# Attention passes of a graph network: turned differences between the second and third sums, all additions after the rate

## The chip, the cores and the metric

The kernel runs on one core of one Trainium2 chip. The metric is device time in microseconds of the whole program; the median of three runs before the change is 5711.46 us (5708.42 to 5717.8).

## What is computed

Four graph layers follow each other on 6250 nodes with 256 channels and 106250 edges sorted by receiver. Each takes a layer norm and a relu of x and adds its result to x. The change touches only the third and the fourth, which are attention layers (called the second and the third layer here, counted from zero; g2 and g3 in the code). The fourth one, cut to what matters:

```python
xl = (x @ W).reshape(n, H, C)                       # 8 heads of 32 channels
logits = leaky_relu(a_src[src] + a_dst[dst], 0.2)   # third layer: + a_edge of each edge
seg_max = segment_max(logits, dst)                  # per receiver
ex = exp(logits - seg_max[dst])
alpha = ex / segment_sum(ex, dst)[dst]
out = segment_sum(xl[src] * alpha[:, :, None], dst) + bias
```

## The kernel before

The edges stand in 880 steps of 128, sorted by receiver; a block is 16 steps, so a pass of `gat` has 55 blocks, done once for each of the two attention layers. Blocks go round in threes over three sets of buffers (`triples`). Each engine has its own program, written out by hand, and the engines meet at semaphores. In block t:

- GpSimd gathers the sender's rows of each step from memory (L1872, sixteen indirect DMAs). The gathers of block t run one block ahead. Ahead of steps 0, 5, 9 and 14 the queue stops at a semaphore, given by the dict `behind` in `gather`: step 9 waits for `q1` of t - 1, which says that the second four sums of block t - 2 are made; step 14 waits for `dt` of t, which says that the turned differences of block t - 1 are made.
- VectorE makes the scores of a block (`score`, L2009 to L2013) when all its rows have landed. Then follow, for the block before, the weighing of the rows (`weigh`, L2084, two halves). Body t then has: one-hot receivers of the next block (`transpose_hot`, L2000); the running maxima within lines of 128 edges (`within`, to L2032); the additions of the first four sums of block t - 1 to the accumulator in SBUF (`add`, L2097 and L2100); the maxima between lines (`between`, L2039 to L2056); four more additions; differences to the maximum (`differ`, L2068 to L2076); the `rate` (L2061) by which the accumulator of a receiver that spans blocks is rescaled; the last eight additions; the rescale (L2111); the scores of block t + 1; the weighing of block t.
- TensorE in body t makes the sums of block t - 1: four groups of four steps, each step a product of the one-hot selection with the weighed rows (`sums`, L1903 and L1906). There are two PSUM buffers, so the third group waits until the first four additions are done, and the last group for the second four. After the fourth group come `factors` (L1920), which needs the rate, and `back` (L1928, in the third layer also L1927), which turns the differences and signals `dt`. Then `spread` (L1889) and `turn` (L1913) for block t + 1.
- ScalarE takes the exponential for the rate (L1974), then, after `dt`, the exponentials of the differences (L1980, L1981), and makes the one-hot selections in two halves (L1962, L1967), each when the sums that read its buffer are made (`summed`, by the list `quarter`).
- SP loads indices, receivers, lines and heads, blocks ahead.

The order on VectorE and TensorE is that of their bodies, quoted in the code below. The order on GpSimd is one queue.

Of the kernel before, what the change touches and what calls it, by code (L numbers as in the profile page):

```python
# [149 lines left out]
def reach(eng, sem, value):  # L150

    if not isinstance(value, int) or value > 0:
        eng.wait_ge(sem, value)
# [1608 lines left out]
def gat(nc, k, tag, edge, own):  # L1762
# [8 lines left out]


    names = ["ix0", "ix1", "ix2", "ln0", "ln1", "ln2", "hd0", "hd1", "hd2", "ae0", "ae1", "ae2", "bc",
             "init", "oh", "z", "zt", "loc", "q0", "q1", "q2", "lev", "arg", "rt", "al", "rs", "d", "dt", "w",
             "msg", "sel", "acc", "c", "v", "mx", "go", "sp"]
    es, s = scope(nc, [tag + n for n in names], [(tag + f"ga{b}", k.gathered.pop()) for b in range(3)])
    with es:
        S = {n: s[tag + n] for n in names + ["ga0", "ga1", "ga2"]}
# [6 lines left out]
        def sb(name, shape, dt=F32):  # L1785
            return es.enter_context(nc.sbuf_tensor(tag + name, shape, dt))
# [13 lines left out]
        z = sb("z", [P, H, U])  # L1800
# [3 lines left out]
        loc = sb("loc", [HU, P])  # L1804
# [9 lines left out]
        arg = sb("arg", [P, HQ])  # L1814
        al = sb("al", [P, HQ])
# [6 lines left out]
        psA = pt("psA", [P, 2, 3, 512])  # L1822
        block = es.enter_context(nc.Block())
        ix, lns, hds, aes, gas = ([S[n + str(b)] for b in range(3)] for n in ("ix", "ln", "hd", "ae", "ga"))
        quarter = [(S["q0"], 1), (S["q1"], 1), (S["q2"], 1), (S["dt"], 2)]
        scores, turned, others, factor = slice(3 * P, 4 * P), slice(0, P), slice(P, 2 * P), slice(3 * P, 3 * P + H)
        full = 16 * U
        pen, pref, suf = slice(0, P), slice(P + 1, 2 * P + 1), slice(2 * P + 1, 3 * P + 1)
# [34 lines left out]
        @block.gpsimd  # L1863
        def _(g):
            def gather(t, b, i):
                g.wait_ge(ix[b], i * 16 + 16)
                behind = {0: (S["dt"], t - 1), 5: (S["zt"], t), 9: (S["q1"], t - 1), 14: (S["dt"], t)}
                for u in range(U):
                    if u in behind:
                        reach(g, *behind[u])  # L1870
                        g.sem_inc(S["go"], 1)
                    g.indirect_dma_start(rows[b][:, u, 0:TW], None, k.sender_rows,  # L1872
                                         bass.IndirectOffsetOnAxis(ap=idx[b][:, u:u + 1], axis=0)
                                         ).then_inc(gas[b], 16)

            triples(g, NB, gather)

        @block.tensor
        def _(pe):
            def tiles_of(t):  # L1880
                return nc.values_load_multi_w_load_instructions(
                    k.node_of[0:1, ds(t * KP, U)], engines=[PE], min_val=0, max_val=NT - 1,
                    skip_runtime_bounds_check_because="made in prepare() from counts of at most NT - 1")[1]

            def spread(t, at):
                pe.wait_ge(S["oh"], t + 1)
                reach(pe, S["z"], t)
                for u in range(U):
                    ins = nc.tensor.matmul(psE[:, u * 3 * H:(u + 1) * 3 * H], oneT[:, u * P:(u + 1) * P],  # L1889
                                           wide(k.recv[:, ds(at[u], 1), :]), start=True, stop=True)  # L1890
                ins.then_inc(S["sp"], 1)

            def sums(t, b, q):
                half = q // 2
                if q % 2 == 0:
                    pe.wait_ge(S["msg"], t * 2 + (half + 1))
                    pe.wait_ge(S["sel"], t * 2 + (half + 1))
                reach(pe, S["acc"], t * U + Q * (q - 1))
                to = psA[:, q % 2]
                for n in range(Q):  # L1900
                    u = q * Q + n
                    if n == 3:
                        ins = nc.tensor.matmul(to[:, 2, 0:RW], sel[:, u, :], rows[b][:, u, :], start=True, stop=True)  # L1903
                        continue
                    for o in range(2):
                        ins = nc.tensor.matmul(to[:, o, n * HALF:(n + 1) * HALF], sel[:, u, :],  # L1906
                                               rows[b][:, u, o * HALF:(o + 1) * HALF], start=True, stop=True)
                return ins

            def turn(t):  # L1910
                pe.wait_ge(S["z"], t + 1)
                reach(pe, S["loc"], t)
                nc.tensor.transpose(psE[:, scores], z[:, :, :].rearrange("p h u -> p (h u)"), k.ident[:, :]  # L1913
                                    ).then_inc(S["zt"], 1)

            def factors(t, b, i):
                pe.wait_ge(S["rt"], t + 1)
                reach(pe, S["rs"], t)
                pe.wait_ge(hds[b], i * 16 + 16)
                nc.tensor.matmul(psT[:, factor], hd[b][:, 2 * HQ * K:2 * HQ * K + P],  # L1920
                                 ratio[:, :, :].rearrange("p q h -> p (q h)"), start=True, stop=True)

            def back(t):
                pe.wait_ge(S["d"], t + 1)
                reach(pe, S["msg"], t * 2)
                if own:
                    nc.tensor.transpose(psT[:, others], me[:, :], k.ident[:, :])  # L1927
                nc.tensor.transpose(psT[:, turned], df[:, :], k.ident[:, :]).then_inc(S["dt"], 1)  # L1928

            def body(t, b, i):  # L1930
                before = (b - 1) % 3
                first = isinstance(t, int) and t == 0
                last_one = isinstance(t, int) and t == NB - 1
                if not last_one:
                    at = tiles_of(t + 1)
                if first:
                    turn(0)
                else:
                    sums(t - 1, before, 0).then_inc(S["q0"], 1)
                    sums(t - 1, before, 1).then_inc(S["q1"], 1)  # L1940
                    sums(t - 1, before, 2).then_inc(S["q2"], 1)
                    sums(t - 1, before, 3)
                factors(t, b, i)
                back(t)
                if not last_one:
                    spread(t + 1, at)
                    turn(t + 1)

            pe.wait_ge(S["init"], 7)
            spread(0, tiles_of(0))  # L1950
            triples(pe, NB, body)
            for q in range(4):
                sums(NB - 1, (NB - 1) % 3, q).then_inc(quarter[q][0], 1)
# [34 lines left out]
        def _(v):  # L1988
# [99 lines left out]
            def add(t, at, q):  # L2088

                summed(v, t, q)  # L2090
                of = psA[:, q % 2]
                for n in range(Q):
                    u = q * Q + n
                    ready = known(v, t * U + u if u else t + 1)
                    to = wide(k.acc[:, ds(at[u], 1), :])
                    if n == 3:
                        ins = nc.vector.tensor_tensor(to, to, of[:, 2, 0:RW], ALU.add)  # L2097
                    else:
                        to = to.rearrange("p (o d) -> p o d", o=2)
                        ins = nc.vector.tensor_tensor(to, to, of[:, 0:2, n * HALF:(n + 1) * HALF], ALU.add)  # L2100
                    if u:
                        ins._wait_ge(S["acc"], ready)
                    else:
                        ins._wait_ge(S["rs"], ready)
                    ins.then_inc(S["acc"], 1)
# [13 lines left out]
            def body(t, b, i):  # L2119
                first = isinstance(t, int) and t == 0  # L2120
                last_one = isinstance(t, int) and t == NB - 1
                after, more = (b + 1) % 3, i + (b + 1) // 3
                if first:
                    transpose_hot(0, 0, 0)
                    score(0, 0, 0)
                else:
                    at = tiles_of(t - 1)
                if not last_one:
                    transpose_hot(t + 1, after, more)
                within(t, b, i)  # L2130
                if not first:
                    add(t - 1, at, 0)
                between(t, b, i)
                if not first:
                    add(t - 1, at, 1)
                differ(t, b, i)
                rate(t, b, i)
                if first:
                    v.sem_inc(S["rs"], 1)
                else:  # L2140
                    add(t - 1, at, 2)
                    add(t - 1, at, 3)
                    rescale(t, at)
                if not last_one:
                    score(t + 1, after, more)
                weigh(t, b, i)

            triples(v, NB, body)
            at = tiles_of(NB - 1)
# [298 lines left out]
```

## Time and profile before

| | us |
|---|---|
| median of three runs | 5711.46 |
| the profiled execution | 5706.35 |
| its span, first to last instruction | 5704.6 |
| TensorE matmul busy | 4025.2 (71%) |
| VectorE busy | 3971.7 (70%) |
| GpSimd busy | 3423.3 (60%) |
| ScalarE busy | 3009.2 (53%) |
| one attention pass, first to last gather | 3043.9 to 4168.3 |

The shares are means over stages with different limits; the change is to be read in the two attention passes alone. There the time of a block, from one weighing to the next, is the number to follow. Idle time of an engine is given with what ended it: "DMA" means that data landed, "issue" that the profile names no releaser, which is also what a wait in the queue's own program looks like.

### The profile page before, as it was taken

How to read it: one execution, taken by the hardware profiler on the slowest of the kernel's cores; microseconds unless marked ns; L12 is line 12 of the kernel's file. 1: busy time of each engine (PE TensorE's matmuls, PEld its weight loads, DVE VectorE, ACT ScalarE, POOL GpSimd, SP SyncE). 2: the span in 40 equal slices, each digit the busy share in tenths (PEclk: the TensorE clock that was granted, in tenths of full speed). 3: DMA queues.
4: the chain of work that ended last, by engine and by line, in shares of the span. 5: the costliest groups of instructions: out<-in, count | busy, mean ns of one | idle time of the engine just before them, and what ended most of it. 6: DMA issues, size and time to landing. Idle time of an engine off the chain costs nothing. (4 is left out here: it accounts for less than half of the span.)

```text
span 5704.6 us, 88020 instructions
## 1 busy us (share of the span) xinstructions
PE 4025.2 (71%) x21347; PEld 3118.0 (55%) x21348; DVE 3971.7 (70%) x8914; ACT 3009.2 (53%) x8448; POOL 3423.3 (60%) x3592
## 2 busy tenths in 40 slices
PE   4799999999867666666665555555576455556656
PEld 3577777777655555555554455444443455555552
DVE  4788888888754333333365888888876788888887
ACT  5799999999626444444444333333344333333331
POOL 2566666666304777777714777777710777777760
PEclk9899999999978888888877777777787677777777
DMA  8433333333204544445424455555511555555542
GB/s 271 102 94 93 94 93 95 93 93 93 74 27 127 135 134 136 134 134 135 123 88 136 144 144 144 143 145 145 145 33 62 144 143 143 144 143 143 143 116 94
DMA packets 693374, 687.48 MB, mean 121 GB/s; under 512 B 458792, under 2 KB 561755, under 8 KB 691471
## 3 DMA queue, kind: packets, MB, share of 16 engines
q0 software_dynamic: 173552, 491.76, 29.6%
q1 hardware_dynamic: 378451, 164.47, 11.5%
q10 hardware_dynamic: 141276, 30.14, 2.6%
q8 instruction: 41, 0.67, 0.0%
q14 instruction: 54, 0.44, 0.0%
HBM read 627.87 MB, written 57.66 MB: 120 GB/s over the span
## 5 line engine op out<-in xcount | busy, mean ns | idle before, releaser
L1872 POOL DMA_INDIRECT g3rows<-sender_rows,g3idx x880 | 840.8, 955 | 528.1 <-issue 267.4
L878 POOL DMA_INDIRECT g1rows<-rows,g1idx x880 | 831.8, 945 | 540.6 <-DMA g1idx<-src_of 272.8
L1109 POOL DMA_INDIRECT c0rows<-rows,c0idx x880 | 860.5, 978 | 483.1 <-issue 343.9
L1872 POOL DMA_INDIRECT g2rows<-sender_rows,g2idx x880 | 843.5, 958 | 410.7 <-issue 281.0
L1138 ACT ACTIVATE c0z<-c0rows,c0sh 128x128 f32<-128x128 f32 x2640 | 792.4, 388 | 0.0
L999 DVE TENSOR_TENSOR acc<-acc,g1psA 128x258 f32 x660 | 279.9, 424 | 720.8 <-PE g1psA L904 566.5
L907 PE MATMUL g1psA<-g1rows,g1sel 128*128 128x129 f32 x2640 | 472.3, 347 | 359.4 <-DMA g1rows<-rows,g1idx 322.3
L907 PEld LDWEIGHTS g1psA<-g1rows,g1sel 128*128 128x128 f32 x2640 | 452.8, 257 | 402.5 <-issue 353.7
L1906 PE MATMUL g3psA<-g3rows,g3sel 128*128 128x136 f32 x2640 | 443.0, 328 | 154.3 <-DVE g3rows L2084 102.5
L1906 PE MATMUL g2psA<-g2rows,g2sel 128*128 128x132 f32 x2640 | 439.5, 328 | 154.6 <-DVE g2rows L2084 102.4
L1230 PE MATMUL c0psA<-c0prod,c0selk 128*128 128x256 f32 x1760 | 547.0, 392 | 1.9 <-DVE acc L1316 1.9
L1906 PEld LDWEIGHTS g3psA<-g3rows,g3sel 128*128 128x128 f32 x2640 | 410.8, 231 | 229.5 <-issue 109.4
L1906 PEld LDWEIGHTS g2psA<-g2rows,g2sel 128*128 128x128 f32 x2640 | 409.1, 235 | 227.2 <-issue 109.3
L1233 PE MATMUL c0psA<-c0prod,c0sel 128*128 128x256 f32 x1760 | 523.9, 379 | 0.0
L1316 DVE TENSOR_TENSOR acc<-acc,c0psA 128x256 f32 x880 | 369.4, 420 | 167.2 <-PE c0psA L1233 148.3
L1230 PEld LDWEIGHTS c0psA<-c0prod,c0selk 128*128 128x128 f32 x1760 | 316.7, 190 | 109.4 <-issue 72.5
L932 ACT ACTIVATE g1fT<-g1psF 128x512 f32<-128x512 f32 x104 | 62.1, 598 | 571.0 <-PE g1psA L904 571.0
L1233 PEld LDWEIGHTS c0psA<-c0prod,c0sel 128*128 128x128 f32 x1760 | 334.7, 190 | 45.7
L2100 DVE TENSOR_TENSOR acc<-acc,g3psA 128x272 f32 x660 | 286.2, 434 | 19.9 <-PE g3psA L1903 2.7
L2100 DVE TENSOR_TENSOR acc<-acc,g2psA 128x264 f32 x660 | 280.6, 425 | 19.8 <-PE g2psA L1903 2.8
L1147 ACT ACTIVATE c0selk<-c0sel,c0sh 128x128 f32<-128x128 f32 x880 | 279.7, 390 | 3.4 <-PE c0psA L1233 0.2
L1974 ACT ACTIVATE g2al<-g2arg 128x2 f32<-128x2 f32 x55 | 11.2, 203 | 508.3 <-DVE g2arg L2056 508.3
(419 smaller groups left out, 8678.1 us busy)
## 6 DMA issues: line engine op xcount, KB each, us to landing
g2bc<-dst_rows SPq DMA_DIRECT2D x55, 512.0 KB, 3.8
g3bc<-dst_rows SPq DMA_DIRECT2D x55, 512.0 KB, 3.9
g1f<-in_edge_attr SPq DMA_DIRECT2D x103, 256.0 KB, 3.4
c0rows<-rows,c0idx POOLq DMA_INDIRECT x880, 2.8
g1rows<-rows,g1idx POOLq DMA_INDIRECT x880
g2rows<-sender_rows,g2idx POOLq DMA_INDIRECT x880
g3rows<-sender_rows,g3idx POOLq DMA_INDIRECT x880
rbf_steps<-prep_extra POOLq DMA_DIRECT2D x7, 1024.0 KB, 10.9
```

The source lines that it names most:

```text
L878: g.indirect_dma_start(rows[b][:, u, 0:D], None, k.table, bass.IndirectOffsetOnAxis(ap=idx[b][:, u:u + 1], axis=0)).then_inc(r_sem[b], 16)
L907: ins = nc.tensor.matmul(to[:, o, n * HALF:(n + 1) * HALF], sel[b][:, u, :], rows[b][:, u, o * HALF:(o + 1) * HALF], start=True, stop=True)
L999: ins = nc.vector.tensor_tensor(to, to, of[:, 0:2, n * HALF:(n + 1) * HALF], ALU.add)
L1109: g.indirect_dma_start(rows[b][:, m, place(n), :], None, k.table, bass.IndirectOffsetOnAxis(ap=idx[b][:, 4 * m + n:4 * m + n + 1], axis=0) ...
L1138: ins = nc.scalar.activation(z[:, m, place(n), 1 + x:5 + x:3, :], row[:, 0:2 + x:1 + x, :], ACT.Copy, scale=sh[b][:, 4 * m + n, 1 + x:2 + x])
L1147: ins = nc.scalar.activation(selk[:, m, n, :], sel[b][:, 4 * m + n, :], ACT.Copy, scale=sh[b][:, 4 * m + n, 0:1])
L1230: nc.tensor.matmul(out, selk[:, m, n, :], prod[:, m, 0, place(n), :, :].rearrange("p k c -> p (k c)"), start=True, stop=False)
L1233: ins = nc.tensor.matmul(out, sel[b][:, 4 * m + n, :], prod[:, m, 1, place(n), :, :].rearrange("p k c -> p (k c)"), start=False, stop=True)
L1316: ins = nc.vector.tensor_tensor(to, to, psA[:, q, u, :], ALU.add)
L1872: g.indirect_dma_start(rows[b][:, u, 0:TW], None, k.sender_rows, bass.IndirectOffsetOnAxis(ap=idx[b][:, u:u + 1], axis=0)).then_inc(gas[b] ...
L1906: ins = nc.tensor.matmul(to[:, o, n * HALF:(n + 1) * HALF], sel[:, u, :], rows[b][:, u, o * HALF:(o + 1) * HALF], start=True, stop=True)
L2100: ins = nc.vector.tensor_tensor(to, to, of[:, 0:2, n * HALF:(n + 1) * HALF], ALU.add)
```

## The change

In TensorE's body, `factors` and `back` move from behind the fourth group of sums to between the second and the third. The last group now has a signal of its own, `q3`, where before `dt` stood for it. In VectorE's body the additions that stood between `within` and `between` and between `between` and `differ` move behind the rate: all sixteen are made in one go there. The wait of `back` for the weighing moves ahead of `factors`. GpSimd's gates follow: step 0 waits for `q3` of t - 2, step 9 for `dt` of t, step 14 for `q3` of t - 1.

```diff
-        quarter = [(S["q0"], 1), (S["q1"], 1), (S["q2"], 1), (S["dt"], 2)]
+        quarter = [(S["q0"], 1), (S["q1"], 1), (S["q2"], 1), (S["q3"], 1)]
@@ gather, GpSimd
-                behind = {0: (S["dt"], t - 1), 5: (S["zt"], t), 9: (S["q1"], t - 1), 14: (S["dt"], t)}
+                behind = {0: (S["q3"], t - 2), 5: (S["zt"], t), 9: (S["dt"], t), 14: (S["q3"], t - 1)}
@@ factors, TensorE
                 pe.wait_ge(S["rt"], t + 1)
+                reach(pe, S["msg"], t * 2)
                 reach(pe, S["rs"], t)
@@ back, TensorE
                 pe.wait_ge(S["d"], t + 1)
-                reach(pe, S["msg"], t * 2)
@@ body, TensorE
                     sums(t - 1, before, 1).then_inc(S["q1"], 1)
-                    sums(t - 1, before, 2).then_inc(S["q2"], 1)
-                    sums(t - 1, before, 3)
                 factors(t, b, i)
                 back(t)
+                if not first:
+                    sums(t - 1, before, 2).then_inc(S["q2"], 1)
+                    sums(t - 1, before, 3).then_inc(S["q3"], 1)
@@ body, VectorE
                 within(t, b, i)
-                if not first:
-                    add(t - 1, at, 0)
                 between(t, b, i)
-                if not first:
-                    add(t - 1, at, 1)
                 differ(t, b, i)
                 rate(t, b, i)
                 if first:
                     v.sem_inc(S["rs"], 1)
                 else:
-                    add(t - 1, at, 2)
-                    add(t - 1, at, 3)
+                    for q in range(4):
+                        add(t - 1, at, q)
                     rescale(t, at)
```

## Rows read from the trace of the kernel before

**Rows 1.** Busy by windows, 51 blocks of each pass: window, length, engines' busy (instructions), clock.

```profile
core 0: us, PE busy (x) PEld busy (x) DVE busy (x) ACT busy (x) POOL busy (x), PEclk, DMA share, GB/s
3106.07:4151.00 1044.93, 613.50 (x3876) 523.70 (x3876) 843.54 (x2041) 396.02 (x1073) 782.81 (x817) 0.75 0.51 145
4475.00:5520.00 1045.00, 627.89 (x3927) 534.32 (x3927) 860.17 (x2092) 406.12 (x1124) 780.26 (x817) 0.75 0.51 143
```

**Rows 2.** Waits, 3106 to 4151 us: who waited for whom, total, times, longest.

```profile
DVE g2z L2009 <- DMA g2rows<-sender_rows,g2idx: 156.0, 52, 3.3
```

**Rows 3.** Timeline, one block, GpSimd: start, length, instruction [idle before]; steps 9, 15.

```profile
3607.85 0.95 POOL L1872 DMA_INDIRECT g2rows<-sender_rows,g2idx  x1 [0.66 <-issue]
...
3615.36 0.95 POOL L1872 DMA_INDIRECT g2rows<-sender_rows,g2idx  x1 [0.30 <-issue]
```

**Rows 4.** Timeline, the same block, VectorE: weighing, first of the scores, next weighing.

```profile
3598.74 4.48 DVE L2084 TENSOR_TENSOR g2rows<-g2rows,g2psT 128x2048 f32<-128x2048 f32 x2
...
3618.29 0.38 DVE L2009 TENSOR_TENSOR g2z<-g2rows,g2psE 128x128 f32<-128x128 f32 x1 [2.97 <-DMA g2rows<-sender_rows,g2idx]
...
3619.23 4.48 DVE L2084 TENSOR_TENSOR g2rows<-g2rows,g2psT 128x2048 f32<-128x2048 f32 x2
```

**Rows 5.** Timeline, the same block, TensorE: the end of the second sums.

```profile
3606.45 0.61 PE L1903 MATMUL g2psA<-g2rows,g2sel 128*128 128x264 f32 x2
```

**Rows 6.** Timeline, convolution stage: what a gather waits for there, and the gather.

```profile
900.80 1.14 PE L1218 MATMUL c0psT<-c0m,c0r 64*128 64x256 f32 x8
902.72 0.94 POOL L1109 DMA_INDIRECT c0rows<-rows,c0idx  x1 [1.55 <-issue]
```

**Rows 7.** Timeline, block 0 of the second layer, which has no additions.

```profile
3068.49 0.42 DVE L2032 TENSOR_TENSOR_SCAN g2loc<-g2ln,g2fwd 128x128 f32<-128x128 bf16 x1
...
3070.04 0.34 DVE L2068 SCALAR_TENSOR_TENSOR g2m<-g2ln,g2cf,g2loc 128x128 f32<-128x128 bf16 x1
...
3071.02 0.16 DVE L2061 SCALAR_TENSOR_TENSOR g2ratio<-g2al,g2quad 128x8 f32<-128x8 f32 x1
3071.23 0.50 PEld L1920 LDWEIGHTS g2psT<-g2ratio,g2hd 128*128 128x128 f32 x2 [4.25 <-DVE g2ratio L2061]
```

**Rows 8.** Timeline, the block of rows 3: maxima, differences, rate, factors, turned differences.

```profile
3604.96 0.49 DVE L2032 TENSOR_TENSOR_SCAN g2loc<-g2ln,g2fwd 128x128 f32<-128x128 bf16 x1
...
3609.94 0.34 DVE L2068 SCALAR_TENSOR_TENSOR g2m<-g2ln,g2cf,g2loc 128x128 f32<-128x128 bf16 x1
...
3610.92 0.16 DVE L2061 SCALAR_TENSOR_TENSOR g2ratio<-g2al,g2quad 128x8 f32<-128x8 f32 x1
...
3611.76 0.41 PEld L1920 LDWEIGHTS g2psT<-g2ratio,g2hd 128*128 128x128 f32 x2
...
3612.12 0.31 PE L1928 MATMUL g2psT<-ident,g2df 128*128 128x128 f32 x1
```

**Rows 9.** Timeline, one block of the third layer, the same places.

```profile
4906.28 4.48 DVE L2084 TENSOR_TENSOR g3rows<-g3rows,g3psT 128x2048 f32<-128x2048 f32 x2
...
4912.50 0.42 DVE L2032 TENSOR_TENSOR_SCAN g3loc<-g3ln,g3fwd 128x128 f32<-128x128 bf16 x1
...
4913.97 0.62 PE L1903 MATMUL g3psA<-g3rows,g3sel 128*128 128x272 f32 x2
...
4917.51 0.34 DVE L2068 SCALAR_TENSOR_TENSOR g3m<-g3ln,g3cf,g3loc 128x128 f32<-128x128 bf16 x1
...
4918.69 0.16 DVE L2061 SCALAR_TENSOR_TENSOR g3ratio<-g3al,g3quad 128x8 f32<-128x8 f32 x1
...
4919.37 0.42 PEld L1920 LDWEIGHTS g3psT<-g3ratio,g3hd 128*128 128x128 f32 x2
...
4919.88 0.27 PE L1928 MATMUL g3psT<-ident,g3df 128*128 128x128 f32 x1
```

**Rows 10.** Busy by windows (columns as rows 1): first sums, third sums.

```profile
3601.16:3604.90 3.74, 3.74 (x15) 3.54 (x16) 3.67 (x5) 0.00 (x0) 2.92 (x3) 0.50 0.39 108
...
3607.21:3609.28 2.07, 2.06 (x14) 1.65 (x14) 1.97 (x12) 0.20 (x1) 1.13 (x2) 1.00 0.90 255
```

**Rows 11.** The page's groups: line, tile, count | busy, mean ns | idle before.

```profile
L2100 DVE TENSOR_TENSOR acc<-acc,g2psA 128x264 f32 x660 | 280.6, 425 | 19.8 <-PE g2psA L1903 2.8
```

More of the change, by code:

```diff
@@ L1773, in gat @@
     names = ["ix0", "ix1", "ix2", "ln0", "ln1", "ln2", "hd0", "hd1", "hd2", "ae0", "ae1", "ae2", "bc",
-             "init", "oh", "z", "zt", "loc", "q0", "q1", "q2", "lev", "arg", "rt", "al", "rs", "d", "dt", "w",
+             "init", "oh", "z", "zt", "loc", "q0", "q1", "q2", "q3", "lev", "arg", "rt", "al", "rs", "d", "dt", "w",
              "msg", "sel", "acc", "c", "v", "mx", "go", "sp"]
```

## The prediction

> **What bounds the kernel now.** I first looked where the changed lines run. They are the two attention passes, second and third layer, 55 blocks each; a stretch of 51 blocks of each shows VectorE busy for 843.54 and 860.17 of 1045 us, and GpSimd for 782.81 and 780.26 [rows 1]. From busy time alone VectorE would be the bound. The view of waits says otherwise: in each block VectorE stands before the first instruction of the next scores until the gathered rows have landed, 156.0 us in 52 blocks, 3.0 us each [rows 2]. So the gathers end last, not VectorE's work.
>
> Next, why the gathers end when they do. Take one steady block of the second layer and count from the start of its weighing, which I call W (3598.74); the next weighing starts at 3619.23, so a block takes 20.49 us [rows 4]. GpSimd issues sixteen gathers, 1.25 us apart (0.95 busy, 0.30 idle). Before the issue of step 9 the idle time is 0.66 [rows 3]: 0.36 us more than usual. That is the gate of step 9, which waits for q1, the end of the second four sums. TensorE ends them at 3606.45 + 0.61 = 3607.06, W + 8.32 [rows 5], and the gather starts at 3607.85, 0.79 us later [rows 3]. The same delay is there where GpSimd stood longer, in the convolution: TensorE ends at 901.94, the gather starts at 902.72 after 1.55 us of idle time, 0.78 later [rows 6]. So the 0.79 us belong to the wake-up, not to the length of the wait.
>
> This closes a loop. Gate of step 9 at W + 9.11; seven gathers, the last starting at 3615.36 and ending 8.46 us after the gate; landing and start of the scores at 3618.29, 1.98 us later; scores until weighing starts, 0.94 us; then the next block's sums. 9.11 + 8.46 + 1.98 + 0.94 = 20.49, which is the measured block [rows 3, 4]. Whatever opens the gate of step 9 later by some time makes every block longer by that time. Everything else has slack.
>
> **The change, part by part.**
>
> *The gate of step 9* no longer waits for q1 but for dt, the turned differences. This is the term that counts, so I need the new place of dt. TensorE now makes factors and turned differences after the second four sums; they wait for VectorE's differences and rate, and VectorE goes there without additions between. I build this chain for the second layer. Local maxima (L2032) end at 3604.96 + 0.49 = 3605.45, W + 6.71 [rows 8]; nothing ahead of that is moved. From there to the start of the differences (L2068) the trace has a case without additions, block 0: its local maxima end at 3068.91, the differences start at 3070.04, 1.13 us [rows 7]. From there to the end of the rate: 3609.94 to 3611.08, 1.14 us in the steady block and 1.14 in block 0 [rows 7, 8]. The rate ends at W + 8.98. TensorE takes it up 0.05 us later in block 0 (3071.18 to 3071.23) [rows 7], and from the first weight load of the factors to the end of the transpose it takes 3611.76 to 3612.43, 0.67 us [rows 8]. dt comes at W + 9.70, against q1 at W + 8.32: **1.38 us later**. With 0.79 for the wake-up, the gate opens at W + 10.49, and the loop becomes 20.49 + 1.38 = 21.87 us.
>
> In the third layer there is one more instruction on VectorE (me) and one more transpose. Counted from its W of 4906.28: local maxima end at 6.64; plus 1.13 is 7.77; differences to the end of the rate 1.34, 9.11; 0.05 and then 0.78 on TensorE, 9.94. Its q1 comes at 4913.97 + 0.62, 8.31 [rows 9]. **1.63 us later.**
>
> Gathers of blocks 2 to 54 have this gate shut behind them in both versions, so 53 blocks per pass: 53 x 1.38 = 73.1 and 53 x 1.63 = 86.4 us. The gathers of block 1 reach step 9 long after block 0's differences and lose nothing.
>
> *The gate of step 14* waits for q3 instead of dt. After the gate of step 9, step 14 is due at W + 10.49 + 5 x 1.25 = W + 16.74. The rate starts 0.16 us before its end, and additions follow it; sixteen additions at 0.425 plus hand-over [rows 11] are some 1.82 us for four. The first four end at W + 10.7, the third sums take 2.07 us to W + 12.8, the last 2.07 us to W + 14.9 [rows 10], and 0.79 makes W + 15.7. That is 1.0 us ahead of need: nothing, as long as the clock stays up (a rival, below).
>
> *The waits on TensorE.* Behind the wait for the rate now stand the third and last sums, the receivers' spread and the turn of the scores. Those who wait for them: VectorE's last eight additions, ScalarE's second half of the selection, step 14. VectorE has nothing else to do meanwhile: it stands some 0.4 us before the third four additions and 0.2 before the last four. It ends the last four at about W + 16.7 and the rescale at W + 17.4; the scores wait for rows until W + 20.9, so 3.5 us of slack hide it. ScalarE's exponentials come four microseconds earlier, and its second half follows q3 near W + 15; neither is awaited before the next block. The wait for the weighing (msg) is moved ahead of the factors, but the weighing ended at W + 4.48 [rows 4], so it costs nothing.
>
> *VectorE's additions* are the same sixteen instructions, only later. No work is removed anywhere. SP waits for d and dt of two blocks before, done long ago; its queue loses nothing. The first gate (step 0, q3 of an earlier block) and step 5 are passed without a stall as now.
>
> *The last block of a pass* has no gather behind it, so there VectorE's path counts, between nothing and one stall on four sums (2.07 us [rows 10]); I take 1 us per pass, 2 in all.
>
> *What the trace does not show* is dt as the opener of a gate that is waited for. Bounds: the delay from a TensorE event to a gather is 0.78 and 0.79 where it is seen [rows 5, 6]; with no delay at all the term would be 0.6 us a block, but no row excludes the same delay for dt, the same kind of event, so I take 0.79. The 0.67 us on TensorE rest on the higher clock; block 0, colder, took longer, and I allow 0.3 us.
>
> Sum: 73.1 + 86.4 + 2 = 161.5 us. The profiled execution, 5706.35 us (span 5704.6), becomes 5867.9; the median of the three runs is 5.1 us above that execution, so I forecast **5873 us**, 2.8% slower. Runs of this kernel differ so little that 0.2% is about what a measurement can tell from no change.
>
> **The rivals.**
>
> *TensorE's clock falls in the middle of the block (slower still).* Granted clock is 0.50 (1.2 GHz) in the first four sums, which take 3.74 us after a pause, and 1.00 (2.4 GHz) in the third, which take 2.07 [rows 10]. The change puts a pause of 2.4 us, with only 0.67 us of work in it, between second and third sums; If third and last sums ran at 0.50, q3 would come at W + 10.76 + 7.5, and with 0.79 at W + 19.0 instead of 16.74: 2.3 us more in each of 106 blocks, 243 us, 6116 us. If instead the rise came so late that first and second sums both ran at 0.50, q1 would fall at W + 9.9, after the rate; 0.9 us a block, 5970 us. For it: the pause; the rows show one clock after a long pause and the other well into the work, and none shows a pause of this kind. Against it: the work within the pause. It decides from the point where sums of a half take so long that q3 misses W + 15.95. The Trainium skill (Trace Analysis, Matmul Optimizations) says that the matmul engine scales its power with use, so that matmuls should run back to back in batches; this speaks against splitting the sums. By that rule up to 243 us come on top; the rows agree in so far as the first sums after the block's long pause run at half the clock, and show no price for a short one.
>
> *VectorE is the bound (no change).* VectorE is busier than GpSimd, 81% against 75% [rows 1], and its work stays the same. If it set the block, the time would stay at 5711. Against it stand the 3.0 us that it waits for rows in every block [rows 2], and the loop above, which adds up to the block without its additions. The Trainium skill (Trace Analysis, Identifying the Most-Contended Engine) says to take the engine with the highest occupancy as the one to optimize; by that rule this edit, which takes nothing from VectorE, changes nothing. The trace does not agree here, as the busiest engine waits in each block.
>
> *The gate no longer binds (faster).* If dt came before GpSimd is ready for step 9, the 0.36 us of stall would vanish, and a block would take 20.49 - 0.36 = 20.13; 106 blocks give 38 us, 5673. It decides where dt comes before W + 7.96 (3607.85 - 0.36 - 0.79), which is 1.74 us earlier than worked out. VectorE would have to make between, differences and rate in a quarter of the time that block 0 took [rows 7], and dt follows q1 on the same engine in any case. Only if the gates were not what holds step 9 could this come.
>
> **How the numbers follow.** Forecast 0.82 (5835 to 5950, including a chain up to 0.25 us shorter a block, and a clock that rises late in a part of the blocks, up to 0.7 us on the mean); clock down in most blocks 0.10 (5950 to 6120); VectorE bound 0.04; gate not binding 0.04. The range 5835 to 5950 leaves out the last three cases, 0.18 together. Faster 0.04, within 0.2% 0.04, slower 0.92.
>
> **What would show it.** In the changed kernel: idle time before the gather of step 9 of about 2.0 us instead of 0.66, with a transpose (L1928 then) ending 0.79 us before it; a block of 21.9 us in the second and 22.1 in the third layer; VectorE's wait for rows about 3.5 us, with new waits of some tenths for the third and last sums; 1.25 us between steps 13 and 14, that is, no stall at step 14. I am wrong if the idle time lies before step 14, if TensorE's third sums take near 3.7 us, if the second sums end after the rate, or if the block stays at 20.5.

## The result, and the profile after

| | before | after |
|---|---|---|
| median of 8 runs | 5711.67 us | 5875.78 us (5871.43 to 5884.35) |
| ratio | 1 | 1.0289, 95% interval 1.0278 to 1.0301 |
| the profiled execution | 5706.35 us | 5874.86 us |

The change makes the kernel 2.9% slower; 5873 us was forecast. The first instruction of the scores runs once in each block, so its first and last start bound each pass. The columns are the instruction, its durations in ns (least, median, most), and the first and last start.

```profile
L2010 DVE TENSOR_TENSOR g2z<-g2rows,g2psE x55: 379/382/384, 3065.0 to 4250.9; 128x128 f32<-128x128 f32 x55
L2010 DVE TENSOR_TENSOR g3z<-g3rows,g3psE x55: 365/366/370, 4509.5 to 5709.2; 128x128 f32<-128x128 f32 x55
```

The same places lay at 3065.7 and 4172.2, 4434.3 and 5541.0 before. The second layer's pass is 1185.9 instead of 1106.5 us, the third's 1199.7 instead of 1106.7: 79.4 and 93.0 us, 172.4 together, while the profiled execution grew by 168.5. The difference lies between the passes and is taken up below.

One block of the changed kernel in order of time, the answer to [rows 3, 4, 5, 8] (start, length, engine, instruction, idle time before it and what ended it; of the line numbers shown, those from 1920 on are one higher than before, but L1928 stays):

```profile
3612.63 0.38 DVE L2010 TENSOR_TENSOR g2z<-g2rows,g2psE 128x128 f32<-128x128 f32 x1 [3.85 <-DMA g2rows<-sender_rows,g2idx]
...
3613.57 4.48 DVE L2085 TENSOR_TENSOR g2rows<-g2rows,g2psT 128x2048 f32<-128x2048 f32 x2
...
3619.79 0.50 DVE L2033 TENSOR_TENSOR_SCAN g2loc<-g2ln,g2fwd 128x128 f32<-128x128 bf16 x1
...
3621.88 0.61 PE L1903 MATMUL g2psA<-g2rows,g2sel 128*128 128x264 f32 x2
...
3622.36 0.16 DVE L2062 SCALAR_TENSOR_TENSOR g2ratio<-g2al,g2quad 128x8 f32<-128x8 f32 x1
3622.44 1.35 DVE L2101 TENSOR_TENSOR acc<-acc,g2psA 128x264 f32 x3
3622.74 0.30 PEld L1921 LDWEIGHTS g2psT<-g2ratio,g2hd 128*128 128x128 f32 x2 [0.67 <-issue]
...
3622.99 0.31 PE L1928 MATMUL g2psT<-ident,g2df 128*128 128x128 f32 x1
...
3624.08 0.94 POOL L1872 DMA_INDIRECT g2rows<-sender_rows,g2idx  x1 [2.06 <-PE g2psT L1928]
...
3634.53 0.38 DVE L2010 TENSOR_TENSOR g2z<-g2rows,g2psE 128x128 f32<-128x128 f32 x1 [3.68 <-DMA g2rows<-sender_rows,g2idx]
```

Counted from the weighing at 3613.57: maxima end at 6.72, the rate at 8.95, dt at 9.73, the gather of step 9 starts at 10.51 after 2.06 us of idle time where it had 0.66 [rows 3]. The next scores start 21.90 us after the last. The profile now names the transpose, L1928, as what ended GpSimd's idle time. The view of waits for 3106 to 4230 us (who waited for whom, total, times, longest) says it for the pass:

```profile
DVE g2z L2010 <- DMA g2rows<-sender_rows,g2idx: 189.2, 52, 3.9
...
POOL g2rows L1872 <- PE g2psT L1928: 105.9, 51, 2.3
...
DVE acc L2101 <- PE g2psA L1903: 28.1, 52, 2.1
```

VectorE waits for rows longer than before, 3.6 us instead of 3.0 a block [rows 2], and its new waits for the third sums, in a few blocks also for the last, 28.1 us in all, end within that slack. It is busy for 860.05 us in 1124 us here, 77%, where it was for 843.54 in 1044.93 [rows 1], 81%: the same work in a longer time. (Its instructions one by one add up to 919 and 918 us; fewer of them overlap now.)

### The profile page after: what moved, and what is told of

Same layout as the page of the kernel before. It is cut to its first block and busy times, and to the rows that moved or that the text cites. A ratio compares the mean times of both kernels' runs of the same rounds, so it can differ in the third digit from the quotient of the medians.

```text
span 5873.1 us, 88042 instructions
## 1 busy us (share of the span) xinstructions
PE 3962.6 (67%) x21347; PEld 3087.3 (53%) x21348; DVE 4001.9 (68%) x8914; ACT 3020.6 (51%) x8448; POOL 3420.8 (58%) x3592
## 5 line engine op out<-in xcount | busy, mean ns | idle before, releaser
L1906 PE MATMUL g2psA<-g2rows,g2sel 128*128 128x132 f32 x2640 | 455.7, 337 | 155.4 <-DVE g2rows L2085 102.1
L1906 PE MATMUL g3psA<-g3rows,g3sel 128*128 128x136 f32 x2640 | 458.1, 337 | 151.7 <-DVE g3rows L2085 102.2
L1906 PEld LDWEIGHTS g3psA<-g3rows,g3sel 128*128 128x128 f32 x2640 | 428.5, 240 | 202.9 <-issue 111.2
L1906 PEld LDWEIGHTS g2psA<-g2rows,g2sel 128*128 128x128 f32 x2640 | 427.4, 244 | 203.2 <-issue 110.8
```

## The experiments

Two theories were set against each other. One: the gate of step 9 closes a loop over the gathers, so the block is the time of the gate's event plus a constant. The other: the new order itself costs, by the split of TensorE's sums, VectorE's late additions, or TensorE's clock.

**e1, the gate of step 9 back on q1.**

```diff
-                behind = {0: (S["q3"], t - 2), 5: (S["zt"], t), 9: (S["dt"], t), 14: (S["q3"], t - 1)}
+                behind = {0: (S["q3"], t - 2), 5: (S["zt"], t), 9: (S["q1"], t - 1), 14: (S["q3"], t - 1)}
```

> The changed kernel with one word of it undone: the gate ahead of step 9 waits for q1 again. Theory (the gate's loop sets the block): q1 comes at W + 8.3 to 8.9, as before, step 14 is due at W + 15.4 and q3 with its 0.79 us comes at W + 15.3, so the block falls back to about 20.5 us and the time to 5710 to 5745 us. Rival (the new order itself costs, through TensorE's split sums, the later additions and the later rescale): the block stays at 22 us and the time at 5875.

Measured 5756.73 us, ratio to before 1.0074 (1.0058 to 1.0091). With one gate undone, 119 of 164 us are gone; the order of work is the changed one in everything else. The time is 12 us above the upper end of what I expected. The timeline of one block shows where the rest stands:

```profile
3608.14 0.61 PE L1903 MATMUL g2psA<-g2rows,g2sel 128*128 128x264 f32 x2
...
3609.54 0.95 POOL L1872 DMA_INDIRECT g2rows<-sender_rows,g2idx  x1 [0.45 <-issue]
```

The last sums end at 3608.75, and 0.79 us later the gather of step 14 starts, after 0.45 us of idle time instead of 0.30. With step 9 early again, step 14 and its q3 bind: in 85 of 106 blocks the idle time before step 14 is over 0.33 us. It is longest, 1.5 to 2.5 us, in eight blocks whose third sums take 2.8 to 3.7 us, where they mostly take 2.06 and, in the third layer, 2.12.

**e2, the kernel before with step 9 on dt.**

```diff
-                behind = {0: (S["dt"], t - 1), 5: (S["zt"], t), 9: (S["q1"], t - 1), 14: (S["dt"], t)}
+                behind = {0: (S["dt"], t - 1), 5: (S["zt"], t), 9: (S["dt"], t), 14: (S["dt"], t)}
```

> The kernel before with the gate of step 9 alone put on dt of t, everything else left in its order. There dt comes at W + 13.67. Theory: the gate opens at W + 14.46 and the block is 14.46 + 8.46 + 1.98 + 0.94 = 25.84 us; 5.35 us more in 106 blocks, 567 us, 6279 us. Rival (the gate does not bind, the order costs): 5711, or the 20.5 us block with a few tenths more.

Measured 6282.02 us, ratio 1.0995 (1.0977 to 1.1013): 3 us from the theory's figure, in the old order. The transpose, and the gathers of step 9 of two blocks:

```profile
3599.76 0.94 POOL L1872 DMA_INDIRECT g2rows<-sender_rows,g2idx  x1 [5.98 <-PE g2psT L1928]
...
3625.67 0.95 POOL L1872 DMA_INDIRECT g2rows<-sender_rows,g2idx  x1 [5.97 <-PE g2psT L1928]
```

```profile
3624.57 0.31 PE L1928 MATMUL g2psT<-ident,g2df 128*128 128x128 f32 x1
```

The gate opens 25.91 us after the last, 0.79 us behind the transpose, and GpSimd has stood idle for six.

**e3, four additions back ahead of the differences.**

```diff
                 between(t, b, i)
+                if not first:
+                    add(t - 1, at, 0)
                 differ(t, b, i)
...
-                    for q in range(4):
+                    for q in range(1, 4):
```

> The changed kernel with the first four additions put back between the maxima between lines and the differences (the other twelve stay behind the rate). Theory: they delay differences, rate and dt by 1.82 us, so the block is 1.8 us longer: 193 us in 106 blocks, 6069 us. Rival (VectorE's additions hide nothing now because all sixteen stand in one go behind the rate): the sums of TensorE start earlier and the time falls below 5875, towards 5711.

Measured 6077.52 us, ratio 1.0639 (1.0621 to 1.0657). Work moved to an earlier place on an engine that waits in each block made the kernel 3.4% slower than the changed one, since it lies ahead of dt:

```profile
3604.26 0.31 PE L1928 MATMUL g2psT<-ident,g2df 128*128 128x128 f32 x1
...
3605.36 0.95 POOL L1872 DMA_INDIRECT g2rows<-sender_rows,g2idx  x1 [3.48 <-PE g2psT L1928]
```

**e9, one step taken out of the chain.**

```diff
-                if not last_one:
-                    transpose_hot(t + 1, after, more)
                 within(t, b, i)
                 between(t, b, i)
                 differ(t, b, i)
                 rate(t, b, i)
+                if not last_one:
+                    transpose_hot(t + 1, after, more)
```

> The changed kernel with one step of VectorE (the one-hot transposes of the next block, 0.75 us, ahead of the maxima) moved behind the rate. Theory (dt by VectorE's chain opens the gate): the rate ends 0.66 us earlier, W + 8.30; where TensorE's second sums (they end at W + 7.6 to 9.3) are already done, dt comes 0.66 earlier, elsewhere it waits for them, so some 0.5 us a block on the mean, 21.5 us, and 5826 us (5800 to 5845). Rival (the length of VectorE's whole list sets the block): nothing is taken away, so 5875.

Measured 5810.36 us, ratio 1.0177 (1.0156 to 1.0198), in the range given and nearer to a full gain of 0.66 us a block: dt came 0.63 us earlier on the mean, so the second sums held it up less than I thought.

Four kernels now have dt as the opener of step 9, at four distances. From their timelines, second layer, means of blocks 3 to 52 (end of the turned differences, counted from the weighing's start; time from scores to scores):

```
kernel            dt at W +   block, us   difference
e9                   9.14       21.35       12.21
after                9.77       21.98       12.21
e3                  11.63       23.85       12.22
e2                  13.64       25.86       12.22
```

The difference is the 0.79 + 8.46 + 1.98 + 0.94 = 12.17 us of the loop behind dt, over a span of 4.5 us and in two orders of work. In the third layer it is 12.17 to 12.20 us for the same four. This is what shows the loop.

**e4 and e5, both orders without the gates of steps 9 and 14.** (Steps 0 and 5 keep theirs.)

```diff
-                behind = {0: (S["q3"], t - 2), 5: (S["zt"], t), 9: (S["dt"], t), 14: (S["q3"], t - 1)}
+                behind = {0: (S["q3"], t - 2), 5: (S["zt"], t)}
```

```diff
-                behind = {0: (S["dt"], t - 1), 5: (S["zt"], t), 9: (S["q1"], t - 1), 14: (S["dt"], t)}
+                behind = {0: (S["dt"], t - 1), 5: (S["zt"], t)}
```

> The changed kernel without the gates ahead of steps 9 and 14 (steps 0 and 5 keep theirs); its order of work is untouched. Theory: the gathers run at their own pitch, 16 x 1.25 us and some 0.2 us that the one-hot transposes cost them, a block of 20.2 us: 5680 us, faster than both kernels. Rival (the new order costs): 5875 stays, as VectorE or TensorE then ends last.

> The kernel before without the gates ahead of steps 9 and 14, its order untouched. Theory: with no gate in the loop both orders run at the pitch of the gathers, some 20.3 us a block as the changed order did without them, so 5689 us or within 10 us of it: the order of the additions and of the turned differences is worth nothing by itself. Rival (the order matters too): this one stays at 5711, or differs from the changed order without gates by more than 10 us.

Measured 5689.27 us for the changed order, ratio 0.9956 (0.994 to 0.9973), and 5688.42 us for the old one, ratio 0.9968 (0.9954 to 0.9982). The two orders take the same time, and both are 0.3 to 0.4% faster than the kernel before. Blocks are 20.30 and 20.21 us in the second layer, the gathers' own pitch, with no idle time on GpSimd but the 0.30 between gathers. In the changed order a stretch of it, with the two gathers of a block that take longer:

```profile
3604.59 0.95 POOL L1872 DMA_INDIRECT g2rows<-sender_rows,g2idx  x1 [0.30 <-issue]
3605.84 1.05 POOL L1872 DMA_INDIRECT g2rows<-sender_rows,g2idx  x1 [0.30 <-issue]
3607.20 1.13 POOL L1872 DMA_INDIRECT g2rows<-sender_rows,g2idx  x1 [0.30 <-issue]
3608.63 0.95 POOL L1872 DMA_INDIRECT g2rows<-sender_rows,g2idx  x1 [0.30 <-issue]
```

So the whole loss hangs on the gates that came with the new order. The order itself costs nothing that these runs can tell, as long as the gathers set the pace.

**e6, the wait for dt moved from step 9 to step 12.**

```diff
-                behind = {0: (S["q3"], t - 2), 5: (S["zt"], t), 9: (S["dt"], t), 14: (S["q3"], t - 1)}
+                behind = {0: (S["q3"], t - 2), 5: (S["zt"], t), 12: (S["dt"], t), 14: (S["q3"], t - 1)}
```

> The changed kernel with its wait for dt moved from step 9 to step 12. Theory: only what stands behind the gate counts. From the gate at W + 10.5 four gathers are left, 4.7 us, and 1.98 and 0.94 us behind them, 18.1 us in all, less than the 20.3 us of the gathers' own pitch, so the wait costs nothing: 5690 us, with no stall at step 12. Rival (the wait for dt costs wherever it is, as the queue stands for an engine further down the chain): near 5875.

Measured 5742.77 us, ratio 1.0061 (1.0044 to 1.0078): 133 us less than with the same wait three steps earlier, but 53 more than expected.

```profile
3618.49 0.95 POOL L1872 DMA_INDIRECT g2rows<-sender_rows,g2idx  x1 [0.30 <-issue]
3619.75 0.95 POOL L1872 DMA_INDIRECT g2rows<-sender_rows,g2idx  x1 [0.30 <-issue]
3621.51 0.95 POOL L1872 DMA_INDIRECT g2rows<-sender_rows,g2idx  x1 [0.81 <-PE g2psA L1903]
```

These are steps 12 to 14 of a block. At step 12, with its wait for dt, GpSimd does not stand any more (0.30). What I left out of the sum is the other gate: step 14 is reached earlier now, and there it stands for q3. By the same loop, q3 at W + 14.68 on the mean with 0.79, two gathers (1.25 + 0.95), 1.98 and 0.94 gives 20.59 us; the mean block is 20.65.

**e7 and e8, TensorE's clock kept up.** Products that nothing reads fill TensorE's pause around the turn of the scores, 21 and 6 in e7, 22 and 6 in e8 (e7 shown):

```diff
+            def idle(n):
+                for _ in range(n):
+                    nc.tensor.matmul(psA[:, 0, 0, 0:P], k.ident[:, :], k.ident[:, :], start=True, stop=True)
...
                     spread(t + 1, at)
+                    if not first:
+                        reach(pe, S["acc"], (t - 1) * U + 3 * Q)
+                    idle(21)
                     turn(t + 1)
+                    idle(6)
```

> The changed kernel with extra products on TensorE (identity by identity, 21 ahead of the turn of the scores and 6 behind it, into PSUM that nothing reads), so that its clock is up when the first sums begin. Theory: the second sums then end near W + 6.6 instead of 7.6 to 9.3, but dt waits for VectorE's rate, so the block stays at 21.9: 5865 to 5876 us. Rival (TensorE's clock in the first half of the block sets the time): 1.7 us less a block, 5690.

> The kernel before with the same extra products (22 and 6). Theory: its gate hangs on the second sums, so here the clock counts: q1 comes near W + 6.6 instead of 8.3, before GpSimd is ready for step 9, the stall of 0.3 us goes and the block falls to the gathers' own 20.3 us: 5692 us. Rival: 5711, if the stall was not the gate's.

Measured 5990.64 us for e7, ratio 1.049 (1.0472 to 1.0507), outside of both theories: faster first and second sums made the changed kernel 2% slower. One block of it, then the busy times of two stretches in it (window, length, TensorE matmul, weight load, VectorE, ScalarE, GpSimd, granted clock):

```profile
3604.34 0.16 DVE L2070 SCALAR_TENSOR_TENSOR g2ratio<-g2al,g2quad 128x8 f32<-128x8 f32 x1
...
3604.74 0.36 PE L1921 MATMUL g2psT<-g2ratio,g2hd 128*128 128x8 f32 x2 [2.86 <-DVE g2ratio L2070]
...
3606.28 3.01 PE L1906 MATMUL g2psA<-g2rows,g2sel 128*128 128x132 f32 x12 [1.01 <-DVE acc L2106]
...
3612.39 0.61 PE L1903 MATMUL g2psA<-g2rows,g2sel 128*128 128x264 f32 x2
...
3613.87 0.95 POOL L1872 DMA_INDIRECT g2rows<-sender_rows,g2idx  x1 [1.85 <-PE g2psA L1903]
```

```profile
3597.90:3601.00 3.10, 2.97 (x24) 2.91 (x25) 3.10 (x3) 0.00 (x0) 2.42 (x3) 1.00 0.41 102
3606.30:3609.00 2.70, 2.70 (x12) 2.70 (x13) 1.67 (x4) 2.67 (x8) 2.09 (x3) 0.50 0.23 64
```

The first sums run at the full clock (1.00, 2.4 GHz), as meant, and the second end at W + 6.27. But then TensorE stands 2.86 us for the rate, works on factors and turned differences, stands another 1.01 us, and the third sums run at 0.50 (1.2 GHz). The last sums end at 3613.00, and 0.87 us later step 14 starts, late by 1.55. This is the first rival of the forecast, called forth, at a smaller price. The third sums take 3.3 to 4.0 us in all 106 blocks, where they mostly took 2.06 and 2.12, but the last take 2.5 and 2.8 on the mean instead of 2.0 and 2.1, so not both run at the low clock throughout. The block is 0.8 and 1.2 us longer than the changed kernel's, where the rival had 2.3. dt itself did not come earlier, 9.84 against 9.77: there the theory holds.

e8: measured 5705.28 us, ratio 0.9988 (0.9979 to 0.9998). The stall ahead of step 9 is gone, but here too TensorE then pauses for VectorE, 2.14 us, and its later sums slow down:

```profile
3612.24 1.81 PE L1906 MATMUL g2psA<-g2rows,g2sel 128*128 128x132 f32 x12 [2.14 <-DVE acc L2105]
...
3612.79 0.95 POOL L1872 DMA_INDIRECT g2rows<-sender_rows,g2idx  x1 [0.31 <-issue]
...
3618.03 0.30 PE L1928 MATMUL g2psT<-ident,g2df 128*128 128x128 f32 x1
...
3619.12 0.95 POOL L1872 DMA_INDIRECT g2rows<-sender_rows,g2idx  x1 [0.37 <-issue]
```

From 3612.20 to 3615.00, with the third sums, the granted clock is 0.74, and to 3618.00 it is 0.68; from 3603.00 to 3611.80 it is 1.00. The first of the two gathers is that of step 9, without a stall. The other is that of step 14, 0.79 us behind the turned differences, which come at W + 14.5 on the mean instead of 13.66. The bind went from one gate to the next, and 6 us are left of the 19 expected.

## Why the prediction was right, and where it was not

**The loop** is shown by the table above: the block follows dt with a constant of 12.2 us, where the forecast added up 12.17. The Trainium skill's rule (Perfetto Trace Analysis, Identifying the Most-Contended Engine) of looking to the engine with the highest occupancy would have led to VectorE. The runs do not agree with it here: VectorE kept its work in every one of them, only its waits changed, and the block went from 20.2 to 25.9 us with the gates.

**Where dt comes.** Forecast W + 9.70, measured 9.77 on the mean of the second layer, 10.08 instead of 9.94 in the third. The part on VectorE was right: the rate ends at 8.96 (8.98 forecast) and 9.16 (9.11). The step that missed is the hand-over to TensorE and its work. I took 0.05 us for the one, from block 0, and 0.67 us for the other. The program writes the bodies of blocks 0 to 2 out ahead of a loop over threes. Measured as in the forecast, from the rate's end to the first weight load, the hand-over takes mostly 0.22, 0.22 and 0.34 us in turn for the three bodies inside the loop (blocks 1 and 2 have 0.05), 0.26 on the mean. The work from there takes 0.55 us, and 0.66 in the third layer where 0.78 was taken. (In rows 8 the load at 3611.76 begins while the last sums still run, to 3612.14; in the new order mostly no sums run there.) So one term was 0.21 too small and the other 0.12 too large, and they partly cancel. With the rate's own 0.02 less and 0.05 more, dt is 0.07 and 0.14 us later than forecast. The row of block 0 was the wrong one to read for a block of the loop; why a body inside the loop takes longer there was not tried.

**The lengthening of a block:** 1.38 and 1.63 us forecast; 21.98 - 20.49 = 1.49 and 22.25 - 20.49 = 1.76 measured. The 0.11 and 0.13 us between them are, up to 0.04, the 0.07 and 0.14 just named.

**The clock rival** had 0.10, for most of the blocks. It shows in five blocks of the two passes, where the last sums end at W + 16.3 or later instead of 14.7 and 15.0, and in block 2 of the second layer, whose gathers of steps 9 and 14 these rows show with the last sums between them (timeline of the changed kernel):

```profile
3118.01 0.94 POOL L1872 DMA_INDIRECT g2rows<-sender_rows,g2idx  x1 [1.70 <-PE g2psT L1928]
...
3121.04 2.51 PE L1906 MATMUL g2psA<-g2rows,g2sel 128*128 128x132 f32 x12
...
3123.39 0.61 PE L1903 MATMUL g2psA<-g2rows,g2sel 128*128 128x264 f32 x2
...
3125.11 0.94 POOL L1872 DMA_INDIRECT g2rows<-sender_rows,g2idx  x1 [1.16 <-issue]
```

In most blocks the first sums run at the low clock and the second end late, at W + 8.5 on the mean, so that TensorE's pause ahead of the factors is short, 0.7 us. In e7 it is 2.9 us on the mean, and there the third sums are slow in every block. That the short pause is what keeps the rival rare is argued, and it does not account for the few blocks: in block 32 of the changed kernel's second layer the second sums end at W + 8.78 and the third take 3.7 us, while in block 31 the second end at W + 7.83, a longer pause, and the third take 2.06. What picks these blocks stays open. The Trainium skill (Perfetto Trace Analysis, Matmul Optimizations) asks for matmuls back to back in batches, which I set against the change. e7 agrees with that; blocks 31 and 32 compared with each other do not, and it did not decide the result.

**The gate of step 14** was said to have 1.0 us to spare. In the second layer q3 comes at W + 14.66 (median), with 0.79 at 15.45, and step 14 is due at 10.51 + 6.25 = 16.76: 1.3 us. e1, e6 and e7 show what happens when this is used up.

**VectorE's slack:** 3.5 us forecast, 3.68 and 3.85 in the two blocks shown. Of the new waits, the third sums cost 0.42 us in the block shown, as said, the last none.

**The sum** came out nearer than its parts. The passes grew by 172.4 us, not by 159.5; the ends of the passes (last scores to last addition) by 1.3 and 0.8, where I took 1 each; and the stretch from the last addition of the second layer to the first gather of the third shrank from 209.2 to 204.3 us, which nothing in the change explains. In the nine other kernels here, with the same code in that stretch, it takes 202.5 (e5, e9) to 209.2 us (e6), so it wanders by some 7 us from one profiled execution to the next; why was not tried. In the profiled execution the sum is missed by 7 us (168.5 against 161.5); the passes alone missed by 13, and the stretch between them took a part of that back. That the forecast of 5873 us lies only 3 us from the median is in part luck.

**The faster rival** needed a gate that does not bind. e4 and e5 are that case, by other means: 5689 and 5688 us, where 5673 was worked out from a pitch of 20.13; the pitch is 20.2 to 20.3.

## What to carry to other kernels

Where a queue that issues work ahead waits at a semaphore, follow the loop from that semaphore through the issues behind it, the landing, and back to the event: if its sum is the measured period, the period moves one for one with the event, whatever the busiest engine is, as long as the rest has slack. When an order is changed, the waits that were chosen for the old order are to be costed first; here they were the whole loss, and both orders without them take the same 5689 us. A second gate behind the first gives a floor of its own, so one gate undone returns only the part up to the next.

## What the runs showed that was not expected

Keeping TensorE busy in its long pause made the changed kernel 2% slower (e7): the second sums ended 2.2 us earlier, which became a pause in the middle, and twelve products behind that pause took 3.01 us where they took 1.62 us at the full clock. Here a faster stage ahead of a fixed wait only moved the pause, and with it the place where the clock is low.

The delay from TensorE's event to the gather that it releases does not depend on how long GpSimd had waited: 0.79 us behind a transpose for idle times of 0.37 (e8) to 5.97 us (e2), and 0.79 to 0.88 behind the last sums (e1, e6, e7). One place differs: in block 2 of the second layer, the last body ahead of the loop, it is 1.11 to 1.12 us behind the last sums in the changed kernel, e1, e6 and e7. And in the changed kernel the hand-over from VectorE's rate to TensorE takes 0.05 us in the bodies written out ahead of the loop and mostly 0.22 to 0.34 us in those inside it.
